# Norms, an integer weight conversion and the final store inside the blocks of the neighbouring stages

**Profile.** One profiled execution on the slowest core, in us unless ns is written; L12 is line 12 of the kernel. 1 busy time (PEld: TensorE's weight loads), 2 busy tenths in 40 slices (PEclk: granted clock), 3 DMA queues, 4 the chain that ended last, 5 costly groups with the idle time before them and its releaser, 6 DMA issues. The chain is left out here.

```text
span 1022.1 us, 24936 instructions; the slowest of 8 cores (1012.0 to 1022.1 us)
## 1 busy us (share of the span) xinstructions
PE 855.8 (84%) x7416; PEld 596.1 (58%) x7471; DVE 649.7 (64%) x1606; ACT 534.3 (52%) x1039; POOL 504.2 (49%) x499
## 2 busy tenths in 40 slices
PE   4998579899899898998899986687777888877898
PEld 3776336656656665666566665455564555565576
DVE  4776367887778787787688773472545675633333
ACT  0344256877768767677586772342214566623221
POOL 5000287787877876878678780113116554500000
PEclk9999589999999999999999999797868999977899
DMA  6400032125325325215412230430401111200000
GB/s 168 139 8 11 4 78 43 39 53 148 65 44 144 79 43 139 48 38 111 117 38 49 44 68 2 127 124 1 182 2 30 29 27 27 37 2 1 1 1 11
DMA packets 139205, 59.31 MB, mean 58 GB/s; under 512 B 122913, under 2 KB 135714, under 8 KB 137922
## 3 DMA queue, kind: packets, MB, share of 16 engines
q1 hardware_dynamic: 139074, 57.71, 23.7%
HBM read 29.90 MB, written 0.52 MB: 30 GB/s over the span
## 5 line engine op out<-in xcount | busy, mean ns | idle before, releaser
L455 POOL TENSOR_TENSOR lo_t<-lo_qc,lo_table 128x256 f32<-128x256 f32 x192 | 150.2, 808 | 61.4 <-ACT lo_qc L775 54.1
L438 POOL TENSOR_TENSOR lo_rn<-lo_ssq,lo_power 128x8 f32<-128x8 f32 x96 | 170.1, 1775 | 19.9 <-DVE lo_ssq L538 19.2
L938 PE MATMUL bank<-lo_wqkv,lo_hT 128*128 128x512 f32 x288 | 147.1, 615 | 8.3 <-ACT lo_sq L783 3.8
L551 DVE TENSOR_TENSOR lo_t<-lo_qc,lo_table 128x512 f32<-128x512 f32 x96 | 74.8, 779 | 13.0 <-ACT lo_qc L775 10.2
L119 POOL MEMSET n_power<- 128x2 f32 x8 | 0.8, 101 | 162.3 <-POOLq L1239 83.3
L955 PE MATMUL bank<-ident_sb,lo_qr 128*128 128x128 f32 x384 | 60.5, 281 | 16.5 <-DVE lo_hu L656 10.7
L572 DVE TENSOR_TENSOR lo_qr<-lo_t,lo_rn 128x512 f32<-128x512 f32 x96 | 65.2, 688 | 13.7 <-POOL lo_t L467 12.5
L955 PEld LDWEIGHTS bank<-ident_sb,lo_qr 128*128 128x128 f32 x384 | 41.7, 141 | 53.2 <-issue 53.2
L467 POOL TENSOR_TENSOR lo_t<-lo_t 128x512 f32<-128x512 f32 x48 | 61.1, 1273 | 17.2 <-DVE lo_t L551 17.1
L529 DVE TENSOR_REDUCE lo_ssq<-lo_sq 128x8 f32<-128x512 f32 x96 | 64.1, 678 | 8.1 <-ACT lo_sq L783 7.8
L938 PEld LDWEIGHTS bank<-lo_wqkv,lo_hT 128*128 128x128 f32 x288 | 47.5, 195 | 35.2 <-issue 33.7
(11 more groups left out here) (344 smaller groups left out, 1914.3 us busy)
## 6 DMA issues: line engine op xcount, KB each, us to landing
lo_vw<-lo_vtok SPq DMA_DIRECT2D x180, 128.0 KB, 3.4
lo_wqkv<-in_lo_Wqkv_dram SPq DMA_DIRECT2D x6, 1536.0 KB, 9.3
rf_W<-in_rf_W_dram SPq DMA_DIRECT2D x2, 2048.0 KB, 11.2
lt_vw<-lt_vtok SPq DMA_DIRECT2D x28, 128.0 KB, 3.0
lo_wo<-in_lo_Wo_dram SPq DMA_DIRECT2D x6, 512.0 KB, 9.8
lo_w<-in_lo_W_dram SPq DMA_DIRECT2D x6, 341.0 KB, 6.8
lt_wqkv<-in_lt_Wqkv_dram SPq DMA_DIRECT2D x2, 768.0 KB, 7.1
lo_w<-in_lo_W_dram SPq DMA_DIRECT2D x6, 192.0 KB, 6.5
```

Of the source, the lines that this page charges most:

```text
L438: pool.tensor_tensor(out=rn[:, n % 4, :], in0=ssq[:, n % 4, :], in1=power[:], op=ALU.pow)\
L455: last = pool.tensor_tensor(out=dst[:, :, o:o + 32], in0=src[:, :, s:s + 32], in1=table[:, i // SEQ % 2, u // 2, row, o:o + 32].unsqueeze( ...
L551: dve.tensor_tensor(out=fresh(t1[:, n % TB, :], HD), in0=fresh(qc[:, n % 4, :], HD), in1=table[:, i // SEQ % 2, t, row, :].unsqueeze(1).to ...
L938: pe.matmul(psum[bank][:], hT[:, i % 2, t * P:(t + 1) * P], wqkv[:, i // SEQ % 2, col:col + CW], start=True, stop=True).then_inc(qkv_ready ...
```

**Timings so far.**

- median time of 2 runs: 1032.83 us (1027.37 to 1038.29)
- the profiled execution: its time: 1023.64 us
- its span on the slowest core: 1022.1 us
- spans of the 8 cores: 1012.0 to 1022.1 us
- mean granted TensorE clock, by core: 0.941 to 0.957
- busy, of the span: PE / PEld: 84% / 58%
- busy: DVE / ACT / POOL: 64% / 52% / 49%

**Computes.**

```python
def _layernorm(x, axis=-1, eps=1e-05):
    m = jnp.mean(x, axis=axis, keepdims=True)
    v = jnp.var(x, axis=axis, keepdims=True)
    return (x - m) / jnp.sqrt(v + eps)
...
x = x + _L0_attn_ref(_layernorm(x, axis=-1), ...)   # attention over groups; q = k = v
x = x + _L0_ffn_ref(_layernorm(x, axis=-1), ...)    # 6 layers of local attention and a gated feed-forward
x = x + _L1_attn_ref(_layernorm(x, axis=-1), ...)   # attention in chunks of 64 tokens
x = x + _L1_ffn_ref(_layernorm(x, axis=-1), ...)    # feed-forward with integer weights
x = x + _L2_attn_ref(_layernorm(x, axis=-1), ...)   # recurrent registers and memory
x = x + _L2_ffn_ref(_layernorm(x, axis=-1), ...)    # 2 layers of local attention and a gated feed-forward
x = x + _L3_attn_ref(_layernorm(x, axis=-1), ...)   # causal attention on a latent
x = x + _L3_ffn_ref(_layernorm(x, axis=-1), ...)    # 8 experts, the best one per token
```

```python
def _dequant(w_int, dtype):
    return w_int.astype(dtype) * jnp.asarray(SCALE, dtype)
wg = _dequant(w_gate, x.dtype)
wu = _dequant(w_up, x.dtype)
wd = _dequant(w_down, x.dtype)
gate = jnp.einsum('bsd,hd->bsh', x, wg)
up = jnp.einsum('bsd,hd->bsh', x, wu)
h = jax.nn.silu(gate) * up
return jnp.einsum('bsh,dh->bsd', h, wd)
```

**Modification.** The body of a norm becomes four functions of a class, one for each engine, and the block of the module behind it calls them first; the norm's own block is gone. Semaphore waits take the place of the barrier (`zt_ready`, `z_ready`). ScalarE begins each module with an activation of one column, with the function that the module uses (Exp, or Silu in gf). The conversion of the integer weights stands between the two halves of the norm on VectorE. SyncE loads the chunk module's weights in that module's block, ahead of those of the modules behind. The store of the result is issued in the last module's block. What ga, ma and la have beside this is the same pattern.

```diff
-def norm_stream(nc, name, x, z, zT, ident, psum, start=None, add=None, waiting=WAITING):
...
-        with nc.Block() as block:
...
+class NormStream:
...
+    def vector(self, dve, between=None):
+        x, z = self.x, self.z
+        for b in range(SEQ):
+            if self.add is not None:
+                tiles = slice(b * NT, (b + 1) * NT)
+                dve.tensor_tensor(out=x[:, tiles, :], in0=x[:, tiles, :], in1=self.add[:, tiles, :], op=ALU.add)\
+                   .then_inc(self.added, 1)
+                dve.wait_ge(self.added, b + 1)
+            for t in range(NT):
+                last = dve.bn_stats(self.stats[:, b, t, :], x[:, b * NT + t, :])
+            last.then_inc(self.stats_ready, 1)
+            dve.wait_ge(self.stats_ready, b + 1)
+            for t in range(NT):
+                last = dve.bn_aggr(self.mv[:, b, t, :], self.stats[:, b, t, :])
+            last.then_inc(self.mv_ready, 1)
+        dve.wait_ge(self.mv_ready, SEQ)
+        if between is not None:
+            between()
+        for b in range(SEQ):
+            dve.wait_ge(self.rstd_ready, b + 1)
+            for t in range(NT):
+                for dst in [self.zs[:, b, t, :]] * (self.zT is not None) + \
+                        ([] if z is None else [z[:, b * NT + t, :]]):
+                    last = dve.tensor_scalar(dst, x[:, b * NT + t, :], self.mv[:, b, t, 0:1],
+                                             self.rstd[:, b, t:t + 1], ALU.subtract, ALU.mult)
+                last.then_inc(self.z_ready, 1)
+        dve.wait_ge(self.z_ready, SEQ * NT)
+    def gpsimd(self, pool):
+        pool.memset(self.power[:], -0.5).then_inc(self.power_ready, 1)
+        pool.wait_ge(self.power_ready, 1)
+        for b in range(SEQ):
+            pool.wait_ge(self.mv_ready, b + 1)
+            pool.tensor_scalar(self.ve[:, b, :], self.mv[:, b, :, 1], EPS, None, ALU.add).then_inc(self.ve_ready, 1)
+            pool.wait_ge(self.ve_ready, b + 1)
+            pool.tensor_tensor(out=self.rstd[:, b, :], in0=self.ve[:, b, :], in1=self.power[:], op=ALU.pow)\
+                .then_inc(self.rstd_ready, 1)
+    def tensor(self, pe):
+        keep_clock(pe, self.psum[7], self.ident, self.waiting)
+        if self.zT is not None:
+            for b in range(SEQ):
+                for t in range(NT):
+                    pe.wait_ge(self.z_ready, b * NT + t + 1)
+                    last = pe.transpose(self.psum[self.banks[b]][:, t * P:(t + 1) * P], self.zs[:, b, t, :],
+                                        self.ident[:])
+                last.then_inc(self.turned, 1)
+    def scalar(self, act):
+        for b in range(SEQ):
+            act.wait_ge(self.turned, b + 1)
+            act.activation(self.zT[:, b * TOK:(b + 1) * TOK], self.psum[self.banks[b]][:, 0:TOK], ACT.Copy)\
+               .then_inc(self.zt_ready, 1)
+def choose_tables(act, ident, idle, func):
+    act.activation(idle[:], ident[:, 0:1], func)
...
-def local_stack(nc, own, z, consts, psum):
+def local_stack(nc, own, x, z, consts, psum, before):
...
+        norm = NormStream(nc, ctx, before, x, z, None, ident, psum)
...
             @block.gpsimd
             def _(pool):
+                norm.gpsimd(pool)
                 pool.wait_ge(cleared, own.CLEARED)
...
+                norm.vector(dve)
                 tables(0)
...
             def _(act):
+                choose_tables(act, ident, idle, ACT.Exp)
                 act.wait_ge(cleared, own.CLEARED)
...
             def _(pe):
+                norm.tensor(pe)
...
+                    if i < SEQ:
+                        pe.wait_ge(norm.z_ready, (i + 1) * NT)
...
-def gated_feed(nc, name, x, zT, weights, psum, ahead):
+def gated_feed(nc, name, x, zT, weights, ident, psum, ahead, before):
...
         with nc.Block() as block:
             @block.gpsimd
             def _(pool):
+                norm.gpsimd(pool)
                 ahead.clear(pool)
             @block.tensor
             def _(pe):
+                norm.tensor(pe)
+                pe.wait_ge(norm.zt_ready, SEQ)
                 pe.wait_ge(wf_ready, 1)
                 def up(j, c):
...
                     act.wait_ge(h_ready.sem, h_ready.prev(j, c))
                     act.activation(sg[:, c, :], psum[B_G[c]][:], ACT.Silu).then_inc(sg_ready.sem, 1)
+                choose_tables(act, ident, idle, ACT.Silu)
+                norm.scalar(act)
                 rounds(act, up, lambda j: None)
             @block.vector
             def _(dve):
-                dve.wait_ge(w_ld, 16 * len(held))
-                dve.tensor_scalar(wf[:].rearrange("p a b -> p (a b)"), wi[:].rearrange("p a b -> p (a b)"),
-                                  float(np.float32(1.0 / 127.0)), None, ALU.mult).then_inc(wf_ready, 1)
+                def dequantize():
+                    dve.wait_ge(w_ld, 16 * len(held))
+                    dve.tensor_scalar(wf[:].rearrange("p a b -> p (a b)"), wi[:].rearrange("p a b -> p (a b)"),
+                                      float(np.float32(1.0 / 127.0)), None, ALU.mult).then_inc(wf_ready, 1)
+
+                norm.vector(dve, dequantize)
                 def up(j, c):
                     dve.wait_ge(sg_ready.sem, sg_ready.done(j, c))
...
-def chunk_attention(nc, name, x, zT, weights, ident, psum, start):
+def chunk_attention(nc, name, x, z, zT, weights, ident, psum, start, before):
...
             @block.tensor
             def _(pe):
+                norm.tensor(pe)
                 pe.wait_ge(w_ld, 16 * len(held))
                 def project(g):
+                    pe.wait_ge(norm.zt_ready, g // NT + 1)
                     pe.wait_ge(rot_ready.sem, rot_ready.done(g - 1))
                     pe.matmul(psum[B_QK][:, 0:TOK], zT[:, g * P:(g + 1) * P], wa[:, 0:2 * CH],
                               start=True, stop=True).then_inc(qk_ps.sem, 1)
...
                 def turn_qk(g):
+                    pe.wait_ge(norm.zt_ready, SEQ)
                     pe.wait_ge(qT_ready.sem, qT_ready.done(g - 1))
                     pe.wait_ge(qkr_ready.sem, qkr_ready.done(g))
                     for w in range(2):
...
             @block.scalar
             def _(act):
+                choose_tables(act, ident, idle, ACT.Exp)
+                norm.scalar(act)
+                act.wait_ge(norm.zt_ready, SEQ)
                 for a in range(2):
                     last = act.activation(zd[:, :, a, :], zT[:, :].rearrange("p (c k) -> p c k", k=CK), ACT.Copy)
                 last.then_inc(zd_ready.sem, 1)
...
-def routed_feed(nc, name, x, zT, weights, ident, psum):
+def routed_feed(nc, name, x, zT, weights, ident, psum, out, before):
...
         h_ps, even_ready, odd_ready, y_ps, x_done = (sem(n) for n in ("h_ps", "even", "odd", "y_ps", "x"))
+        stored = sem("stored")
+
         with nc.Block() as block:
+            @block.sync
+            def _(sp):
+                sp.wait_ge(x_done, E)
+                sp.dma_start(out.rearrange("b (t p) c -> p (b t) c", p=P), x[:]).then_inc(stored, 16)
+                sp.wait_ge(stored, 16)
+
+            @block.gpsimd
+            def _(pool):
+                norm.gpsimd(pool)
+
             @block.tensor
             def _(pe):
+                norm.tensor(pe)
                 pe.wait_ge(w_ld, 16 * len(held))
+                pe.wait_ge(norm.zt_ready, SEQ)
                 for t in range(NTILE):
                     last = pe.matmul(l_bank[:, t * E:(t + 1) * E], zT[:, t * P:(t + 1) * P], wr[:],
                                      start=True, stop=True)
...
                 load_weights(sp, later["ca"], wts("ca"))
             def load_middle(sp):
+                load_chunk(sp)
                 for n in ("gf", "ma"):
                     load_weights(sp, later[n], wts(n))
                 lt.load_first(sp)
...
             with ExitStack() as own:
                 zT = sb("z2T", [P, SEQ * TOK], ctx=own)
-                norm_stream(nc, "n2", x, None, zT, ident, psum, start=load_chunk, add=z)
-                chunk_attention(nc, "ca", x, zT, later["ca"], ident, psum, load_middle)
-                norm_stream(nc, "n3", x, None, zT, ident, psum)
-                gated_feed(nc, "gf", x, zT, later["gf"], psum, lt)
-                norm_stream(nc, "n4", x, z, zT, ident, psum)
-                memory_attention(nc, "ma", x, z, zT, later["ma"], ident, psum, load_end)
+                chunk_attention(nc, "ca", x, z, zT, later["ca"], ident, psum, load_middle, "n2")
+                gated_feed(nc, "gf", x, zT, later["gf"], ident, psum, lt, "n3")
+                memory_attention(nc, "ma", x, z, zT, later["ma"], ident, psum, load_end, "n4")
             clear_semaphores(nc)
-            norm_stream(nc, "n5", x, z, None, ident, psum)
-            local_stack(nc, lt, z, consts, psum)
+            local_stack(nc, lt, x, z, consts, psum, "n5")
         clear_semaphores(nc)
         with ExitStack() as own:
             zT = sb("z6T", [P, SEQ * TOK], ctx=own)
-            norm_stream(nc, "n6", x, None, zT, ident, psum, add=z)
```

(55 more changed lines are left out.)

**Estimate beforehand.** The prediction took the short serial chains between engines to set the time: 5.3 + 3.6 + 5.1 + 1.1 + 0.5 = 15.6 us off about 1030 gives 1014 us, between 1001 and 1025 in 8 of 10 cases.

**Outcome.** Faster: a run takes 1.0% less time than it did.

The changed kernel takes 1015.04 us (median of 17 runs), the kernel before 1027.36 us (median of 16): a ratio of 0.9897, with a 95% interval of 0.9872 to 0.9922, so 1.0% faster. The forecast was 1014 us, counted from 1030, with a gain of 15.6 us. The kernel before turned out 2.6 us quicker than 1030, and the gain is 12.3 us by these medians and 10.6 by the ratio. The question is where the rest went. (The ratio is of the executions in which neither die ran at a lower clock than the other; the medians are of all.)

A forecast was written before the change was run, and what follows sets the result against it.

The forecast's parts named there:

- Base: Whole kernel: gains are counted from about 1030 us, between the median before of 1032.83 and the profiled run's 1023.64.
- The sum: Whole kernel: all gains on the serial chains together, 15.6 us, giving 1014 us.
- Within the stages themselves nothing is changed: All stages: only the serial chains at their starts get shorter; no loss is set against the gains.
- The six norms with a transpose: Norm to first matmul: without table load and barrier the matmul starts 0.88 us earlier each, 5.3 us together.
- Six second loads: First exponential or Silu of six stages: four loads counted, those just after a wait for another engine, 5.1 us.
- The two local stacks: First transposes of each stack: 1.28 us for the load and an estimated half microsecond for the barrier, 3.6 us together.
- The conversion: Integer weights' conversion of 1.07 us moves into the time GpSimd takes the power: 1.1 us gained.
- The barrier before the store: End of the kernel: the barrier ahead of the result's store goes, 0.5 us gained.
- The rival, weights that come late: Chunk stage and two behind: TensorE waits for weights, 9 us each, kernel 1057 us; slower by over 2%: chance 0.03.

**Why the prediction held, and what its sum left out.**

The kernel became faster because work left the serial chains at the start of each stage (statistics, power, scaling, transpose, copy, first projection). Most of it is ScalarE's table loads: the one-column activation runs the eight loads while ScalarE would wait anyway, and it is worth 7.1 us by the medians (without it the changed kernel takes 1021.18 us, with it 1014.08, and the runs do not overlap). Joining the blocks without it gave 4.0 us (from 1025.18), and that takes in the barriers, six second table loads, the conversion and the store, and the cost that follows; these were not tried one by one. That cost is GpSimd's memsets: with the norm in the stage's block they start beside VectorE's last scalings and block them, 4.93 us for a pair instead of 0.6 in the integer feed-forward, 1.80 in the grouped attention and 1.05 in the chunk attention. With the memsets made to wait for the scalings, and nothing else changed, every scaling took its usual 0.34 us and the integer feed-forward fell from 23.9 to 17.0 us. The kernel took 1008.92 us, 5.2 below the changed one by medians and 2.8 by the ratios to the kernel before, as other stages became longer. That the memsets account for all that the gain lacks is therefore not shown.

- **Base.** The forecast counted from about 1030 us; 16 runs gave 1027.36. By medians the sum of 15.6 us was 3.3 too large and the base 2.6 too high. That 1014 us came so near the measured 1015.04 is in part luck, as the two errors cancel.
- **The sum.** From the kernel before to the one without the blocking it is 1025.18 - 1008.92 = 16.3 us, close to the 15.6, but stage by stage the terms do not fit. The three stages with blocked scalings lost 5.2 us, where the terms promised a gain. The five others gained 17.4, more than the terms for them.
- **The step that failed** is the sentence "Within the stages themselves nothing is changed", by which nothing stood against the gains. The order between engines was changed: in the kernel before the norm's block ended with a barrier, and GpSimd began its stage's memsets only behind it. The barrier did more than cost time; it kept the memsets off the scalings, all of which took 336 to 349 ns there. The trace could have told: on one of the eight cores of the kernel before, the conversion of the integer weights ran beside the same memsets and took 3.67 us, on the seven others 1.07.
- **The six norms with a transpose, 0.88 us each as read from the last one.** The last norm bore out about that: transposes to first matmul fell from 1.48 to 0.62 us. Three of the six were the blocked ones, and there the gain did not show: the integer feed-forward became 2.3 us longer, the grouped attention 1.9 and the chunk attention 1.0.
- **Six second loads, four of them counted, 5.1 us, as a gain of the early activation.** They went by another way: they vanish with the common block even without the activation (44 loads before, 38 with the blocks joined). The count was low by its own rule too: five of the six had a wait for another engine just ahead.
- **The two local stacks, 3.6 us together, with a load at 1.28 each.** Undersized: they became 4.0 and 4.1 us shorter. In the stack of 2 layers a load on the chain made TensorE wait 2.59 us instead of 1.31, and the granted clock over the next 6.9 us was 0.60 instead of 1.00.
- **The conversion, 1.07 us into the time of the power.** It did move there and took 0.76; the stage was slower all the same (23.9 us from norm to norm, 21.6 before), and 17.0 once the memsets waited.
- **The barrier before the store, 0.5 us.** On the slowest core of each kernel the store was issued 0.35 us after the last addition before and 0.08 after the change, a gain of 0.27 us.
- **The rival, weights that come late** because SyncE issues the next stages' loads right behind the chunk stage's: no such wait appeared. The chunk stage's first projection started at 651.12 us, right behind the norm's last transposes (651.08), and the conversion of the integer weights 0.17 us behind the statistics. Its price was added up wrong: three waits of 9 us on top of the forecast make 1041 us; 1057 is 1030 and the waits without any gain.

The Trainium skill, on the page "SBUF — State Buffer", section "Who interferes with whom", says that VectorE's `tensor_scalar` in a two-port mode and GpSimd share a port pair, and that whoever comes first holds it while the other fully blocks. The trace agrees as far as it goes: scalings that began beside a memset lasted until it had ended, and took 0.34 us each once they were apart. Whether they ran in a two-port mode is not shown. The trace adds that a scaling was held through several memsets in a row (it began beside that of lt_hT and ended after that of lt_vw), and that not all work of GpSimd does this: beside its power (0.71 us) the first pair of scalings took 0.62 us. The Trainium skill, on the page "ScalarE: Activation LUTs", section "What ACT_TABLE_LOAD costs", gives about 1283 ns for a table load; the trace has 1283.

**What to carry to other kernels.**

A barrier that is taken out also held work apart: before joining two blocks, list what each engine will now start early, and look for a long memset of GpSimd beside a short VectorE instruction on the chain. One wait for the finished scalings gives the order back without the barrier; here it made one stage 6.9 us shorter, and the kernel 2.8 us by the ratios and 5.2 by the medians, which is within the spread of its runs. And give ScalarE a first activation of its stage's function while it would wait anyway; a load on the chain costs its own time and can cost TensorE its clock as well.

**What was not expected of the hardware.**

A blocked VectorE instruction shows in the trace as a long one and not as idle time: 4858 ns for a scaling that takes 346 ns at the median. It stayed blocked across three memsets back to back (0.53, 2.66 and 1.83 us). Also, the 2-layer local stack took either 159.1 to 159.5 us or 164.5 to 164.6 on the cores of one execution, by whether TensorE ran a stretch near its end at half clock. With the memsets made to wait all eight cores took 164.5 to 164.6, so that part of what the integer feed-forward gained was lost there; that the one brought on the other is not shown.
